# Distance attention with one position product per table slice, for queries and keys together

## The chip, the cores and the metric

One core of a Trainium2 chip runs the whole program. The metric is device time in microseconds (us) of one execution. Before the change the median of three runs is 4277.99 us (4274.96 to 4281.38).

## The reference

Activations of shape (8, 512, 128) go through one layer: an attention whose weights are sigmoids of sums of sines ("wave"), a mixture of experts, a second attention with relative positions ("distance"), and the mixture of experts again. Each has a layer norm ahead of it and a residual around it. Only the distance attention is changed. It has 16 heads of 8 dimensions:

```python
scores = jnp.einsum('bqhd,bkhd->bhqk', q, k) / math.sqrt(HEAD_DIM)
distance = pos_q[:, None] - pos_q[None, :]
pos_emb = dist_emb[MAX_POS - 1 + distance]
scores = scores + jnp.einsum('bqhd,qkd->bhqk', q, pos_emb)
scores = scores + jnp.einsum('bkhd,qkd->bhqk', k, pos_emb)
probs = jax.nn.softmax(scores, axis=-1)
ctx = jnp.einsum('bhqk,bkhd->bqhd', probs, v)
```

The two position terms depend on a query and on the distance, and on a key and on the distance. Both take their embedding from one table.

## The kernel before

The stages run one after the other, each a block with a barrier at its end: projections and wave attention, experts, the projections of the second attention (`project_block`, layer b), `distance_attention` (L1511), experts, output. `project_block` splits each fp32 number of q, k and of the table into three bf16 parts (h, m, l). A product then has six pairs of parts, laid out as 48 contraction rows: `LEFT` names the part of one factor in each group of 8 rows, `RIGHT` that of the other. Queries are stored by `LEFT`, keys by `RIGHT`. The table is stored twice: rising by `LEFT` for the keys' term and falling by `RIGHT` for the queries' term (L293 to L296).

`distance_attention` takes two batches at once, 32 batch-heads (`BH`). A *unit* u is a tile of 128 queries (q = u // 4) against a tile of 128 keys (kt = u % 4): 64 units. A row of partitions is a query or a key. Position work goes over *pairs* of positions: a window of 128 columns of the table is the weights (L1709), and the moving operand holds one even and one odd position, in rows 0 to 47 and 64 to 111, with zeros elsewhere, so that one matmul gives the terms of two positions with 32 batch-heads each, 64 columns. GpSimd lays out this operand (`spread`, L1655: `qb` from `qs`, `kb` from `ks`).

The steps of a unit, in the order of the list `unit_steps` (L1530), which all engines follow:

- `r1` x4: the queries' position term, with keys in the partitions, for 32 queries in each fill (16 matmuls, L1709). ACT copies each fill of 1024 columns from PSUM to the tile `r1` (L1785).
- `r2` x4: the keys' position term in the same manner, with queries in the partitions, into the tile `r2`.
- `c` x4 (`content`, L1714): for 8 batch-heads each, PE multiplies q by k (L1721) and adds the transposed `r1` (L1724). DVE adds `r2` and writes the scores `S` (L1822), then takes maxima (L1830). At kt 3 DVE also subtracts them (L1837).
- In a unit with kt 0 the work on the query tile before is woven in: `e` x16 (PE transposes `S`, L1733; ACT takes exponentials, L1794), `pv` (weights times values, L1749), `o` (outputs, L1758 and L1802).

All fills go through one ring of three PSUM slots, `psR`, of 1024 columns each (`RING`, `free_slot`): a fill waits until the engine that reads the fill three before it has taken it. The copies of `r2` wait for DVE's last add of the unit before (L1783); those of `r1` have no such wait. Content fill 0 waits for the last `r1` copy (L1717), and DVE's first add for the last `r2` copy (L1821). PE waits for the queries' spread at `r1`, for the keys' spread at `r2` (L1698, L1702). SP loads the keys of a unit after the content of the unit two before it (L1620), and GpSimd then spreads them.

Of the kernel before, what the change touches and what calls it, by code (L numbers as in the profile page):

```python
# [15 lines left out]
P = 128  # L16
# [21 lines left out]
LEFT = "hhmhlm"  # L38
RIGHT = "hmhlhm"
# [8 lines left out]
def build(nc, a):  # L48
    ctx = ExitStack()
    with ctx:  # L50
# [8 lines left out]
        dram["t_parts"] = nc.dram_tensor("t_parts", (NR, 2, WIN), BF16, kind="Internal").ap()  # L59
# [100 lines left out]
def project_block(nc, sb, ps, sem, layer, a, X, V, ident, mv, rstd, dram, params, bound):  # L160
# [10 lines left out]
    with ExitStack() as c:  # L171
# [26 lines left out]
        if wave:  # L198
            t_full = sb(c, "t_full", [HD, 2, WIN])
            t_rest = sb(c, "t_rest", [HD, 2, WIN])  # L200
            t_part = {w: sb(c, "t_" + w, [HD, 2, WIN], BF16) for w in "hml"}
# [40 lines left out]
        def _(sp):  # L242
# [40 lines left out]
            if wave:  # L283
                for b in range(2, B):
                    load_x(b)
                sp.wait_ge(t_clear, 1)
                sp.dma_start(t_full[:, 0, 0:WIN - 1], a["table_up"]).then_inc(t_loaded, 16)
                sp.dma_start(t_full[:, 1, 0:WIN - 1], a["table_down"]).then_inc(t_loaded, 16)
# [13 lines left out]
            if wave:  # L302
                sp.wait_ge(t_stored, 32 * len(LEFT))

# [122 lines left out]
        if wave:  # L427
            @block.gpsimd
            def _(pool):
# [5 lines left out]
                pool.wait_ge(t_loaded, 32)  # L435
# [17 lines left out]
        def _(act):  # L453
# [12 lines left out]
            def take_side(b, s):  # L466
# [1044 lines left out]
def distance_attention(nc, sb, ps, sem, a, X, ident, dram):  # L1511

    PAIRS = P // 2
# [5 lines left out]
    CH = 4  # L1521
    CP = P // CH
    HB = BH // 4
# [6 lines left out]
    def unit_steps(u):  # L1530
# [3 lines left out]
        if u < NU:  # L1534
            for k in range(CH):
                out.append(("r1", u, k))
        if kt == 0 and q:
            if u < NU:
                out += [("r2", u, k) for k in range(2)]
            for j in range(NPAIR):  # L1540
# [3 lines left out]
                if u < NU and j in (1, 3):  # L1544
                    out.append(("r2", u, 2 + j // 2))
# [8 lines left out]
        else:  # L1554
            out += [("r2", u, k) for k in range(CH)]
# [6 lines left out]
    by_act = {step: n + 1 for n, step in enumerate(s for s in fills if s[0] in ("r1", "r2", "e"))}  # L1562
    by_dve = {step: n + 1 for n, step in enumerate(s for s in fills if s[0] in ("c", "o"))}

    with ExitStack() as c:
        T = sb(c, "T", [ROWS, 2, WIN], BF16)
        qs = sb(c, "qs", [ROWS, 2, BH, P], BF16)
        ks = sb(c, "ks", [ROWS, 2, BH, P], BF16)
        qb = sb(c, "qb", [ROWS, 2, PAIRS, 2, BH], BF16)
        kb = sb(c, "kb", [ROWS, 2, PAIRS, 2, BH], BF16)  # L1570
        r1 = sb(c, "r1", [P, BH, P])
        r2 = sb(c, "r2", [P, BH, P])
# [32 lines left out]
        def _(sp):  # L1605
# [28 lines left out]
            for at in (0, ODD):  # L1634
                sp.dma_start(T[at:at + NR, :, at // ODD:WIN],
                             dram["t_parts"][:, :, 0:WIN - at // ODD]).then_inc(t_loaded, 16)
# [13 lines left out]
        def _(pool):  # L1650
# [9 lines left out]
            def spread_q(q):  # L1660
                pool.wait_ge(qs_loaded[q % 2], 32 * (q // 2 + 1))
                if q >= 2:
                    pool.wait_ge(filled, fill["r1", (q - 2) * QT + QT - 1, CH - 1] + 1)
                spread(qb[:, q % 2, :, :, :], qs[:, q % 2, :, :], qb_ready)

            def spread_k(u):
                pool.wait_ge(ks_loaded[u % 2], 32 * (u // 2 + 1))
                if u >= 2:
                    pool.wait_ge(filled, fill["r2", u - 2, CH - 1] + 1)
                spread(kb[:, u % 2, :, :, :], ks[:, u % 2, :, :], kb_ready)  # L1670

            pool.memset(kb[:], 0.0).then_inc(zeroed, 1)
# [8 lines left out]
        def _(pe):  # L1681
# [10 lines left out]
            def positions(kind, u, k):  # L1692
                q, kt = divmod(u, QT)
                qt = q % QT
                if kind == "r1":
                    src, way, w0 = qb[:, q % 2, :, :, :], 1, L - 1 + P * kt - P * qt
                    if k == 0:
                        pe.wait_ge(qb_ready, 2 * (q + 1))  # L1698
                else:
                    src, way, w0 = kb[:, u % 2, :, :, :], 0, L - 1 + P * qt - P * kt  # L1700
                    if k == 0:
                        pe.wait_ge(kb_ready, 2 * (u + 1))  # L1702
                n = fill[kind, u, k]
                slot = free_slot(n)
                for j in range(CP // 2):
                    pair = k * (CP // 2) + j
                    w = w0 - 2 * pair
                    out = slot[:, j // 8, :].rearrange("p (h n) -> p n h", h=BH)
                    mm = pe.matmul(out[:, 2 * (j % 8):2 * (j % 8) + 2, :], T[:, way, w:w + P],  # L1709
                                   src[:, pair, :, :], start=(j % 8 == 0), stop=True,  # L1710
# [3 lines left out]
            def content(u, k):  # L1714
                q = u // QT
                if k == 0:
                    pe.wait_ge(act_took, by_act["r1", u, CH - 1])  # L1717
# [5 lines left out]
                for j in range(HB):  # L1723
                    mm = pe.matmul(slot[:, j, :], r1[:, k * HB + j, :], ident[:], start=False, stop=True,  # L1724
# [39 lines left out]
            for kind, i, k in plan:  # L1764
                if kind in ("r1", "r2"):
                    positions(kind, i, k)
# [10 lines left out]
        def _(act):  # L1777

            def keep(kind, u, k):
                n = fill[kind, u, k]  # L1780
# [138 lines left out]
```

## Time and profile before

| | us |
|---|---|
| median of 3 runs | 4277.99 |
| the profiled execution, whole | 4281.09 |
| its span in the trace | 4279.3 |
| PE busy | 3602.2 (84%), 27092 matmuls |
| DVE busy | 3409.0 (80%) |
| ACT busy | 2868.0 (67%) |
| GpSimd (POOL) busy | 1271.6 (30%) |

The profile is of one execution. An engine's busy time counts its instructions from start to end, and those of PE overlap, so a mean duration of one matmul is longer than the distance between two. The order of time (the timeline) merges instructions of one line that follow each other, and gives in brackets how long the engine was idle before and what released it. The granted clock is 1.00 at 2.4 GHz and 0.50 at 1.2 GHz. The distance attention lies between 2624.4 and 3924.4 us.

### The profile page before, as it was taken

To read this page: it belongs to the slowest core of one execution; us is meant where nothing else is said; L and a number is where in the kernel's file an instruction comes from. 1 tells how busy PE (TensorE), PEld (TensorE's weight loads), DVE (VectorE), ACT (ScalarE), POOL (GpSimd) and SP (SyncE) were. 2 spreads that over 40 slices of the span, in tenths; PEclk is the share of its full clock that TensorE was granted. 3 is DMA by queue.
4 is the path that set the end of the run, shared out by engine and by line. 5 is a ranking of instruction groups with operands and counts; after the bars stand their busy time and mean duration, and the time that the engine had idled before them with its cause. 6 is when DMAs were issued, how large, how long until landed. Compare 5 with 4: busy or idle time off the path is not lost. (4 is left out here: it accounts for less than half of the span.)

```text
span 4279.3 us, 71834 instructions
## 1 busy us (share of the span) xinstructions
PE 3602.2 (84%) x27092; PEld 2304.4 (54%) x27092; DVE 3409.0 (80%) x4519; ACT 2868.0 (67%) x2433; POOL 1271.6 (30%) x918
## 2 busy tenths in 40 slices
PE   3799999999999999999658814999999999998890
PEld 2233333333333333333347814989989889987690
DVE  6899999999999999999465544777777777776662
ACT  3899999999999999999323313555565565654430
POOL 2111111112112121212003343544544544531245
PEclk8899999999999999999869957999999999998895
DMA  5000000000000000000221227222223223312022
GB/s 141 17 12 6 12 12 12 6 12 12 12 9 9 12 12 12 6 12 9 99 71 36 61 65 164 54 47 59 55 45 59 55 45 59 61 31 80 20 64 67
DMA packets 149707, 174.78 MB, mean 41 GB/s; under 512 B 63824, under 2 KB 124848, under 8 KB 141264
## 3 DMA queue, kind: packets, MB, share of 16 engines
q1 hardware_dynamic: 140752, 153.35, 15.5%
q0 software_dynamic: 8704, 17.84, 1.8%
q8 instruction: 186, 3.05, 0.3%
q14 instruction: 65, 0.53, 0.0%
HBM read 119.04 MB, written 52.10 MB: 40 GB/s over the span
## 5 line engine op out<-in xcount | busy, mean ns | idle before, releaser
L704 PE MATMUL psA<-wave,diag 128*128 128x512 f32 x3072 | 1445.5, 622 | 136.5 <-DVE score L860 86.7
L772 ACT ACTIVATE wave<-wave 128x2048 f32<-128x2048 int32 x640 | 1181.2, 1904 | 3.6 <-DVE wave L847 2.2
L704 PEld LDWEIGHTS psA<-wave,diag 128*128 128x128 f32 x3072 | 584.4, 197 | 897.5 <-issue 699.2
L1785 ACT COPY r<-psR 128x1024 f32<-128x1024 f32 x512 | 482.6, 1039 | 358.1 <-PE psR L1709 357.5
L641 POOL TENSOR_TENSOR diag<-ident,par 128x128 f32<-128x128 f32 x384 | 292.6, 788 | 1441.0 <-PE psA L704 1441.0
L1655 POOL COPY kb<-ks 48x2048 bf16<-48x2048 bf16 x128 | 486.4, 3800 | 638.2 <-DMA ks<-kb_parts 534.5
L822 DVE TENSOR_SCALAR wave<-s,par 128x2048 int32<-128x2048 int32 x480 | 612.1, 1275 | 0.0
L847 DVE TENSOR_SCALAR wave<-wave 128x2048 int32<-128x2048 int32 x512 | 609.3, 1215 | 0.0
L1822 DVE TENSOR_TENSOR S<-psR,r 128x1024 f32<-128x1024 f32 x256 | 313.5, 1225 | 290.1 <-PE psR L1724 272.0
L737 ACT ACTIVATE s<-psS,par 128x1024 int32<-128x1024 f32 x256 | 282.8, 1105 | 132.4 <-PE psS L667 132.4
L1794 ACT ACTIVATE W<-psR 128x1024 f32<-128x1024 f32 x256 | 252.2, 1040 | 150.7 <-PE psR L1733 150.7
L860 DVE SCALAR_TENSOR_TENSOR score<-wave,par,psA 128x1024 f32<-128x1024 f32 x256 | 317.7, 1272 | 39.2 <-PE psA L704 39.2
L860 DVE SCALAR_TENSOR_TENSOR score<-wave,par,score 128x1024 f32<-128x1024 f32 x256 | 316.4, 1275 | 0.0
L1733 PE MATMUL psR<-ident,S 128*128 128x128 f32 x2048 | 269.5, 289 | 48.6 <-DVE S L1837 47.6
L1837 DVE TENSOR_SCALAR S<-S,m 128x512 f32<-128x512 f32 x512 | 307.8, 674 | 2.3
L1830 DVE TENSOR_REDUCE mx<-S 128x8 f32<-128x1024 f32 x256 | 297.8, 1210 | 0.0
L1709 PE MATMUL psR<-qb,T 112*128 112x64 bf16 x4096 | 244.5, 248 | 41.3 <-POOL qb L1655 41.3
L1733 PEld LDWEIGHTS psR<-ident,S 128*128 128x128 f32 x2048 | 241.5, 149 | 66.7 <-DVE S L1837 56.5
L1724 PE MATMUL psR<-ident,r 128*128 128x128 f32 x2048 | 266.8, 273 | 0.0
L1709 PEld LDWEIGHTS psR<-qb,T 112*128 112x128 bf16 x4096 | 237.0, 126 | 45.1 <-issue 42.1
L1709 PE MATMUL psR<-kb,T 112*128 112x64 bf16 x4096 | 245.8, 247 | 17.2 <-POOL kb L1655 17.2
L1709 PEld LDWEIGHTS psR<-kb,T 112*128 112x128 bf16 x4096 | 233.5, 125 | 23.3 <-POOL kb L1655 19.9
(254 smaller groups left out, 4473.7 us busy)
## 6 DMA issues: line engine op xcount, KB each, us to landing
ks<-kb_parts SPq DMA_DIRECT2D x128, 384.0 KB, 5.9
qs<-qb_parts SPq DMA_DIRECT2D x32, 384.0 KB, 8.5
ys<-f_ys SPq DMA_DIRECT2D x36, 256.0 KB
wave_out<-og SPq DMA_DIRECT2D x33, 256.0 KB, 2.1
o<-wave_out SPq DMA_DIRECT2D x8, 1024.0 KB, 5.1
qp<-qa_parts SPq DMA_DIRECT2D x32, 192.0 KB, 3.5
kp<-ka_parts SPq DMA_DIRECT2D x32, 192.0 KB, 4.0
f_wu<-in_w_up SPq DMA_DIRECT2D x2, 2048.0 KB, 10.4
```

What stands on the lines that cost most here:

```text
L704: mm = pe.matmul(psA[:, kt, :], diag[:, h % 2, f, :], wave[:, h % 2, f, kt * L:(kt + 1) * L], start=(f == 0), stop=(f == PE_F - 1), skip_g ...
L772: act.activation(wave[:, h % 2, f, :], angle[:, h % 2, f, :], ACT.Sin, scale=float(TWO_PI / 2.0 ** 32)).then_inc(sine, 1)
L822: dve.tensor_scalar(angle[:, h % 2, f, :], src, scalar, par[:, u, row, h * NF + f:h * NF + f + 1], ALU.mult, ALU.add).then_inc(turned if f ...
L847: dve.tensor_scalar(angle[:, h % 2, f - 1, :], at, 32 - FRAC, None, ALU.logical_shift_left).then_inc(cut, 1)
L860: dve.scalar_tensor_tensor(out=score[:, u * HG + h, cols], in0=wave[:, h % 2, f, cols], scalar=par[:, u, 1, h * NF + f:h * NF + f + 1], in ...
L1655: pool.tensor_copy(dst[rows, :, odd, :], src[rows, :, :].rearrange("r h (n two) -> r n h two", two=2)[:, :, :, odd]).then_inc(ready, 1)
L1709: mm = pe.matmul(out[:, 2 * (j % 8):2 * (j % 8) + 2, :], T[:, way, w:w + P], src[:, pair, :, :], start=(j % 8 == 0), stop=True, skip_group ...
L1733: mm = pe.matmul(slot[:, i, kt * P:(kt + 1) * P], S[:, 2 * j + i, kt * P:(kt + 1) * P], ident[:], start=(kt == 0), stop=True, is_transpose ...
L1785: act.copy(dst[:, :, k * CP:(k + 1) * CP].rearrange("p h (a n) -> p a h n", a=2), psR[:, n % RING, :, :].rearrange("p a (h n) -> p a h n", ...
L1822: dve.tensor_tensor(S[:, hs, kt * P:(kt + 1) * P], psR[:, n % RING, :, :].rearrange("p a (h n) -> p (a h) n", n=P), r2[:, hs, :], ALU.add) ...
L1830: dve.tensor_reduce(mx[:, hs, kt], S[:, hs, kt * P:(kt + 1) * P], AX.X, ALU.max).then_inc(maxed, 1)
L1837: dve.tensor_scalar(S[:, h, :], S[:, h, :], m[:, h:h + 1], None, ALU.subtract).then_inc(shifted, 1)
```

## The change

- Within each tile of 128, layer b's queries are stored in reverse order (ACT reads the projection backwards). For a pair of positions, the query's term and the key's term then need the same window of the table, which is stored once, in its own order of parts, `TABLE`; `LEFT` and `RIGHT` are put in another order to fit it.
- `qb` and `kb` become one tile `qk` of four slots, and the tiles `r1` and `r2` one tile `r`. A position matmul has 128 columns: two queries and two keys for 32 batch-heads. There are 64 in a unit, for 128.
- Position steps are one kind, `r`, eight to a unit, of eight matmuls each. A fill has 1024 columns as before: 8 queries and 8 keys in each half. ACT's copy writes runs of 8 elements instead of 16, in both halves of `r`.
- Every copy waits for DVE's last add of the unit before. Content fill 0 waits for the last of all eight copies. Position fill 0 waits for the spreads of queries and keys.
- The context of a tile is turned back by reading `psO` in reverse when it is taken (L1802).

```diff
-LEFT = "hhmhlm"
-RIGHT = "hmhlhm"
+LEFT = "hhhmml"
+RIGHT = "mhlhmh"
+TABLE = "mlhmhh"
...
-                    for way, order in enumerate((LEFT, RIGHT)):
-                        for r, w in enumerate(order):
-                            sp.dma_start(dram["t_parts"][r * HD:(r + 1) * HD, way, :],
-                                         t_part[w][:, way, :]).then_inc(t_stored, 16)
+                    for r, w in enumerate(TABLE):
+                        sp.dma_start(dram["t_parts"][r * HD:(r + 1) * HD, :], t_part[w][:]).then_inc(t_stored, 16)
...
-                    act.activation(full[s][:, u, :], psQ[:, u, :], ACT.Identity, bias=qbias[:],
+                    queries = psQ[:, u, :].rearrange("p (t n) -> p t n", n=P)
+                    act.activation(full[s][:, u, :].rearrange("p (t n) -> p t n", n=P),
+                                   queries if wave else queries[:, :, ::-1], ACT.Identity, bias=qbias[:],
...
-    CH = 4
+    CH = 8
     CP = P // CH
+    HALF = CP // 2
...
         if u < NU:
-            for k in range(CH):
-                out.append(("r1", u, k))
+            out += [("r", u, k) for k in range(CH - 2 if kt == 0 and q else CH)]
         if kt == 0 and q:
-            if u < NU:
-                out += [("r2", u, k) for k in range(2)]
             for j in range(NPAIR):
...
                 if u < NU and j in (1, 3):
-                    out.append(("r2", u, 2 + j // 2))
+                    out.append(("r", u, CH - 2 + j // 2))
...
-            def positions(kind, u, k):
+            def positions(u, k):
                 q, kt = divmod(u, QT)
...
+                mine, theirs = q % 2, 2 + u % 2
+                w0 = L - 1 + P * (kt - q % QT) - (P - 1)
+                if k == 0:
+                    pe.wait_ge(qb_ready, 2 * (q + 1))
+                    pe.wait_ge(kb_ready, 2 * (u + 1))
+                slot = free_slot(fill["r", u, k])
+                for j in range(HALF):
+                    pair = k * HALF + j
+                    w, n = w0 + 2 * pair, 2 * j % HALF
+                    out = slot[:, 2 * j // HALF, :].rearrange("p (s h n) -> p s n h", s=2, h=BH)
+                    mm = pe.matmul(out[:, :, n:n + 2, :], T[:, w:w + P],
+                                   qk[:, mine:theirs + 1:theirs - mine, pair, :, :], start=(n == 0), stop=True,
                                    skip_group_check=True)
                 mm.then_inc(filled, 1)
 
             def content(u, k):
                 q = u // QT
                 if k == 0:
-                    pe.wait_ge(act_took, by_act["r1", u, CH - 1])
+                    pe.wait_ge(act_took, by_act["r", u, CH - 1])
...
-            def keep(kind, u, k):
-                n = fill[kind, u, k]
+            def keep(u, k):
+                n = fill["r", u, k]
                 act.wait_ge(filled, n + 1)
-                if kind == "r2" and u:
+                if u:
                     act.wait_ge(dve_took, by_dve["c", u - 1, 3])
-                dst = r1 if kind == "r1" else r2
-                act.copy(dst[:, :, k * CP:(k + 1) * CP].rearrange("p h (a n) -> p a h n", a=2),
-                         psR[:, n % RING, :, :].rearrange("p a (h n) -> p a h n", h=BH)).then_inc(act_took, 1)
+                act.copy(r[:, :, :, k * CP:(k + 1) * CP].rearrange("p s h (a n) -> p a (s h) n", a=2),
+                         psR[:, n % RING, :, :].rearrange("p a (m n) -> p a m n", n=HALF)).then_inc(act_took, 1)
...
-                act.copy(oS[:], psO[:, i, :, :].rearrange("p g n -> p (g n)")).then_inc(o_taken, 1)
+                act.copy(oS[:].rearrange("p (g n) -> p g n", g=GPB), psO[:, i, :, ::-1]).then_inc(o_taken, 1)
```

## Rows read from the trace of the kernel before

**Rows 1.** Busy time by stretch; the header names the columns.
```profile
core 0: us, PE busy (x) PEld busy (x) DVE busy (x) ACT busy (x) POOL busy (x), PEclk, DMA share, GB/s
2624.40:3924.40 1300.00, 1214.73 (x18560) 1150.28 (x18560) 959.62 (x1191) 746.67 (x801) 615.12 (x161) 0.97 0.27 53
```

**Rows 2.** Order of time in one plain unit: start, duration, engine, line.
```profile
2657.91 3.67 PEld L1709 LDWEIGHTS psR<-qb,T 112*128 112x128 bf16 x64
...
2659.11 7.43 ACT L1785 COPY r<-psR 128x1024 f32<-128x1024 f32 x8 [5.12 <-PE psR L1709]
...
2665.02 7.65 POOL L1655 COPY kb<-ks 48x2048 bf16<-48x2048 bf16 x2 [8.25 <-DMA ks<-kb_parts]
2665.09 0.52 PEld L1721 LDWEIGHTS psR<-ks,qs 112*128 112x128 bf16 x8
...
2665.56 0.86 PEld L1724 LDWEIGHTS psR<-ident,r 128*128 128x128 f32 x8
...
2666.69 5.20 DVE L1822 TENSOR_TENSOR S<-psR,r 128x1024 f32<-128x1024 f32 x4 [2.74 <-PE psR L1724]
...
2670.36 1.72 PEld L1709 LDWEIGHTS psR<-qb,T 112*128 112x128 bf16 x29
```

**Rows 3.** Order of time in a kt 0 unit and at the start of the next.
```profile
3023.60 9.75 DVE L1837 TENSOR_SCALAR S<-S,m 128x512 f32<-128x512 f32 x8
...
3031.03 3.68 PE L1733 MATMUL psR<-ident,S 128*128 128x128 f32 x16 [2.97 <-DVE S L1837]
...
3042.32 1.97 PE L1733 MATMUL psR<-ident,S 128*128 128x128 f32 x16
...
3059.37 7.57 ACT L1785 COPY r<-psR 128x1024 f32<-128x1024 f32 x8 [3.42 <-PE psR L1709]
...
3065.56 0.64 PE L1721 MATMUL psR<-ks,qs 112*128 112x128 bf16 x8
```

**Rows 4.** The page's groups of instructions: busy, mean ns of one, idle before.
```profile
L1785 ACT COPY r<-psR 128x1024 f32<-128x1024 f32 x512 | 482.6, 1039 | 358.1 <-PE psR L1709 357.5
...
L1794 ACT ACTIVATE W<-psR 128x1024 f32<-128x1024 f32 x256 | 252.2, 1040 | 150.7 <-PE psR L1733 150.7
```

**Rows 5.** Order of time at the stage's end: ACT's last exponentials, then PE.
```profile
3918.71 1.94 ACT L1794 ACTIVATE W<-psR 128x1024 f32<-128x1024 f32 x2 [0.95 <-PE psR L1733]
...
3920.70 0.78 PEld L1749 LDWEIGHTS psDO<-W,Vb 128*9 128x9 f32 x32 [0.45 <-ACT W L1794]
```

**Rows 6.** Order of time in a kt 3 unit: the keys' position matmuls.
```profile
3087.91 3.75 PE L1709 MATMUL psR<-kb,T 112*128 112x64 bf16 x64 [0.83 <-POOL kb L1655]
```

**Rows 7.** Order of time in unit 0: the first position matmuls of queries and of keys.
```profile
2641.76 6.48 PE L1709 MATMUL psR<-qb,T 112*128 112x64 bf16 x64 [41.27 <-POOL qb L1655]
...
2649.12 3.75 PE L1709 MATMUL psR<-kb,T 112*128 112x64 bf16 x64 [0.88 <-POOL kb L1655]
```

**Rows 8.** Busy time in stretches of 2 us, columns as in rows 1.
```profile
3028.00:3030.00 2.00, 0.06 (x2) 0.00 (x0) 2.00 (x1) 1.01 (x1) 2.00 (x1) 0.96 0.00 0
3030.00:3032.00 2.00, 0.97 (x5) 0.97 (x6) 2.00 (x4) 0.00 (x0) 0.69 (x1) 0.50 0.00 0
...
3036.00:3038.00 2.00, 2.00 (x25) 1.58 (x18) 2.00 (x7) 0.33 (x1) 0.00 (x0) 0.83 0.00 0
```

**Rows 9.** The same in two other kt 0 units.
```profile
2710.00:2712.00 2.00, 0.22 (x4) 0.05 (x1) 2.00 (x1) 1.01 (x1) 1.90 (x1) 1.00 0.00 0
2712.00:2714.00 2.00, 1.76 (x9) 1.76 (x10) 2.00 (x6) 0.00 (x0) 0.00 (x0) 0.60 0.00 0
2714.00:2716.00 2.00, 2.00 (x21) 1.64 (x23) 1.93 (x5) 1.20 (x2) 0.00 (x0) 0.54 0.00 0
...
3188.00:3190.00 2.00, 0.59 (x11) 0.42 (x8) 2.00 (x1) 1.01 (x1) 2.00 (x1) 1.00 0.00 0
3190.00:3192.00 2.00, 0.54 (x5) 0.54 (x6) 2.00 (x3) 0.00 (x0) 1.12 (x1) 1.00 0.00 0
```

**Rows 10.** Order of time in the first projections: issues of the table's stores.
```profile
95.14 0.82 SPq L295 DMA_DIRECT2D t_parts<-t_h  x2
```

More of the change, by code:

```diff
@@ L198, in project_block @@
         if wave:
-            t_full = sb(c, "t_full", [HD, 2, WIN])
-            t_rest = sb(c, "t_rest", [HD, 2, WIN])
-            t_part = {w: sb(c, "t_" + w, [HD, 2, WIN], BF16) for w in "hml"}
+            t_full = sb(c, "t_full", [HD, WIN])
+            t_rest = sb(c, "t_rest", [HD, WIN])
+            t_part = {w: sb(c, "t_" + w, [HD, WIN], BF16) for w in "hml"}
         psT = ps(c, layer + "_psT", [P, 2, L])
@@ L286, in _ @@
                 sp.wait_ge(t_clear, 1)
-                sp.dma_start(t_full[:, 0, 0:WIN - 1], a["table_up"]).then_inc(t_loaded, 16)
-                sp.dma_start(t_full[:, 1, 0:WIN - 1], a["table_down"]).then_inc(t_loaded, 16)
+                sp.dma_start(t_full[:, 0:WIN - 1], a["table"]).then_inc(t_loaded, 16)
             for b in range(B):
@@ L302, in _ @@
             if wave:
-                sp.wait_ge(t_stored, 32 * len(LEFT))
+                sp.wait_ge(t_stored, 16 * len(TABLE))
         @block.vector
@@ L1554, in unit_steps @@
         else:
-            out += [("r2", u, k) for k in range(CH)]
             out += [("c", u, k) for k in range(4)]
@@ L1561, in distance_attention @@
     fill = {step: n for n, step in enumerate(fills)}
-    by_act = {step: n + 1 for n, step in enumerate(s for s in fills if s[0] in ("r1", "r2", "e"))}
+    by_act = {step: n + 1 for n, step in enumerate(s for s in fills if s[0] in ("r", "e"))}
     by_dve = {step: n + 1 for n, step in enumerate(s for s in fills if s[0] in ("c", "o"))}
     with ExitStack() as c:
-        T = sb(c, "T", [ROWS, 2, WIN], BF16)
+        T = sb(c, "T", [ROWS, WIN], BF16)
         qs = sb(c, "qs", [ROWS, 2, BH, P], BF16)
         ks = sb(c, "ks", [ROWS, 2, BH, P], BF16)
[L1569 to L1572, printed above, removed]
+        qk = sb(c, "qk", [ROWS, 4, PAIRS, 2, BH], BF16)
+        r = sb(c, "r", [P, 2, BH, P])
         S = sb(c, "S", [P, BH, L])
@@ L1662, in spread_q @@
                 if q >= 2:
-                    pool.wait_ge(filled, fill["r1", (q - 2) * QT + QT - 1, CH - 1] + 1)
-                spread(qb[:, q % 2, :, :, :], qs[:, q % 2, :, :], qb_ready)
+                    pool.wait_ge(filled, fill["r", (q - 2) * QT + QT - 1, CH - 1] + 1)
+                spread(qk[:, q % 2, :, :, :], qs[:, q % 2, :, :], qb_ready)
             def spread_k(u):
@@ L1668, in spread_k @@
                 if u >= 2:
-                    pool.wait_ge(filled, fill["r2", u - 2, CH - 1] + 1)
-                spread(kb[:, u % 2, :, :, :], ks[:, u % 2, :, :], kb_ready)
-            pool.memset(kb[:], 0.0).then_inc(zeroed, 1)
+                    pool.wait_ge(filled, fill["r", u - 2, CH - 1] + 1)
+                spread(qk[:, 2 + u % 2, :, :, :], ks[:, u % 2, :, :], kb_ready)
+            pool.memset(qk[:, 2:4], 0.0).then_inc(zeroed, 1)
             pool.wait_ge(zeroed, 2)
@@ L1690, in free_slot @@
                 return psR[:, n % RING, :, :]
-            def positions(kind, u, k):
+            def positions(u, k):
                 q, kt = divmod(u, QT)
[L1694 to L1702, printed above, removed]
-                n = fill[kind, u, k]
[L1704 to L1710, printed above, removed]
+                mine, theirs = q % 2, 2 + u % 2
[10 more added lines that the diff above has]
+                                   qk[:, mine:theirs + 1:theirs - mine, pair, :, :], start=(n == 0), stop=True,
                                    skip_group_check=True)
@@ L1723, in content @@
                 for j in range(HB):
-                    mm = pe.matmul(slot[:, j, :], r1[:, k * HB + j, :], ident[:], start=False, stop=True,
+                    mm = pe.matmul(slot[:, j, :], r[:, 0, k * HB + j, :], ident[:], start=False, stop=True,
                                    is_transpose=True, skip_group_check=True)
@@ L1764, in _ @@
             for kind, i, k in plan:
-                if kind in ("r1", "r2"):
-                    positions(kind, i, k)
+                if kind == "r":
+                    positions(i, k)
                 elif kind == "c":
@@ L1903 @@
         "w_sh_down": x["L0_ffn_W_sh_down"].reshape(HT, P, D).transpose(1, 0, 2),
-        "table_up": table,
-        "table_down": table[:, ::-1],
+        "table": table[:, ::-1],
     }
```

19 lines of the change are left out of this document (9 added, 10 removed).

## The prediction

> **What bounds the kernel now.** I read the busy table by stage first [rows 1]. The distance attention takes 1300 of the 4279.3 us of the span and is the only stage that the change rewrites; TensorE (PE) is busy for 93% of it, VectorE (DVE) for 74%, ScalarE (ACT) for 57%. That share invites the conclusion that halving the position matmuls pays. So I went to the order of time of one unit [rows 2]. The reader should see there that a plain unit (kt 1 to 3) has a period of 2670.36 - 2657.91 = 12.45 us: 128 position matmuls in 7.18 us (eight fills of 0.90), then the four content fills in 5.27. Beside it run the eight ACT copies in 7.43 us, 0.92 from one to the next. ACT is thus a little slower than the PE fills that feed it: the position part has two limits that lie on each other, and only PE's is halved. What keeps PE at 93% is overlap: ACT copies of the new unit start at +1.2 while DVE still adds the old one (to 2671.89, or +1.53), and PE begins content fill 0 at +7.18, while ACT is still at its last copies (to +8.63).
>
> The fourth kind of unit (kt 0) also holds the exponentials of the tile before. There I looked for the wait that ends last [rows 3]: DVE's eight subtractions stretch to 9.75 us from 3023.60, while GpSimd copies keys (it is busy throughout the first row of [rows 8]), and PE stands idle for 2.97 us until 3031.03.
>
> **The change, part by part.**
>
> *Position matmuls.* 8192 of 64 columns become 4096 of 128. The spacing now is 7.18/128 = 56 ns, and eight content matmuls of 128 columns with a weight load of the same width start in the 0.47 us before the eight transposes do (the content fill of 1.33 less 0.86) [rows 2], so I take 58 ns each and 0.46 us a fill in place of 0.90. PE loses 3.5 us of work in each of 64 units, 225 in all. This is worth nothing by itself, as the copies stay eight of 1024 elements a unit.
>
> *Copies.* The runs written get shorter (8 elements for 16). Runs of 16 take 1039 ns and a whole row without breaks takes 1042 in the exponentials [rows 4], so the pattern has no price between those two: I take zero. Ends: a gain is excluded by that same pair, a loss of up to 5% (0.4 us a unit, 19 in all) I leave in the range as my estimate.
>
> *Three waits in a ring.* First, every copy writes the common tile r with both parts, so now copy 0 too waits for DVE's last add of the unit before; only copies of r2 did. Behind it on ACT stand all eight copies, and PE, which has three slots, waits for them. Second, content fill 0 waits for the last copy (it waited for r1's fourth alone). Behind it on PE the whole content phase is queued, and DVE's adds wait for that. Third, DVE's adds wait for fills as before. So one unit is now a closed chain, last add to last add: eight copies 7.43, handing over 0.05 (as PE starts 0.05 after an exponential's end [rows 5]), content fill 0 from 2665.09 to DVE's start at 2666.69, 1.60, four adds 5.20 [rows 2], handing over 0.05. That is 14.33 us against 12.45: +1.88. PE's halved fills lie beside the copies and do not enter.
>
> - kt 2, 16 units: 16 x 1.88 = 30.
> - kt 1, 15 units: before, copies ran until 3059.37 + 7.57 = 3066.94 but content began at 3065.56 [rows 3]: +1.4, 21; the first one +1.9.
> - kt 3, 16 units: before, PE waited about 1 us for the spread keys in the middle (0.83 in the row shown) [rows 6], which the longer unit takes up: +0.9 each, 14.
>
> Together 67.
>
> *The keys' wait is moved forward.* Position fill 0 now waits for both spreads. The keys' copies begin 7.1 us after the content two units back and take 7.65 [rows 2], ready at +14.8, against two units' distance less the work, +14.3 for a plain unit: 0.5 late, hidden behind the wait on DVE (1.53) except at kt 3, where GpSimd has the queries' spread in between: +0.5 x 16 = 8 us, but only if units stay at 14.3. In unit 0 nothing hides it: PE began at 2641.76 and would begin at 2649.12 [rows 7]; first fill about 1.1, copies 7.43, so content at 2657.7 for 2652.7: +5.
>
> *Units kt 0.* The front part (six fills, two exponentials and so on) is paced by ACT already and starts 0.4 later; PE's idle 2.97 us before 3031.03 [rows 3] absorbs it, since DVE and the key spread set that moment. After it nothing changes. I take 0; ends -1 and +1.5 us each, -15 to +23.
>
> *TensorE's clock.* This is the term I am least sure of. In a new plain unit, PE works 0.46 of each 0.92 us while it waits for slots, and after the eighth fill it stands for 2.3 us (fill 7 can start when copy 4 has left, about +6.35, and ends at +6.8; content starts at +9.15). Rows of before show what such stretches do: in the stop of 2.97 us the clock fell, from 2.4 to 1.2 GHz, 0.50 granted until 3036.7, some 6.8 us [rows 8]; in a stop of 2.0 us it fell for about 3.4; in one of 2.9 us, it did not [rows 9]. The new stops are of that size, every unit has one, and each comes out of some 5 us at half work, which none of the rows has. So I expect a fall in nearly every unit. At 1.2 GHz, 16 transposes took 3.68 us for 1.97 [rows 3], so a low stretch costs 0.47 of what it overlaps of the content phase. Overlaps of 3.4 (the short stretch wholly in it) to 5.7 (the long one less the rest of the stop) cost 1.6 to 2.7; earlier starts less. I take 2.3 for 49 units: 113. Ends: 0 (clock holds), and 5.27 x 0.87 = 4.6 a unit, 225, where the whole content phase runs low.
>
> *Small things.* Six table stores fewer at 0.41 from a queue that issues back to back [rows 10]: -2. The table's preparation on GpSimd is halved beside other work; reversed reads move no more elements: 0.
>
> **Sum**, against the profiled execution's 4281.1 us: +67 +5 -2 +113 = +183, 4464. The median of the runs shown lies 3 us lower, so 4461.
>
> **The rivals.**
> - *The clock holds.* For it: the one stop of 2.9 us that passed. Against: the stop of 2.0 us, shorter than the new ones, that did not pass. Waits alone: 67 + 8 + 5 - 2 = +78, 4356. The Trainium skill ("TensorE: Matmul & The Clock Gate", section "HAM oscillation — how this bites in real kernels") tells of falls at waits of some 3 to 5 us; by this the new 2.3 us would pass. The trace disagrees, with a fall at 2.0 [rows 9].
> - *Strided results slow the matmuls.* The new output strides are 32 bytes (64 before), and 128 columns could take twice the 56 ns that 64 took: 0.90 a fill. ACT's 0.92 still hides it; PE's stop shrinks to 1.8 us after full work, and the clock falls perhaps every second time: 70 + 8 of waits less overlap, + 56: about 4404. The Trainium skill ("SBUF — State Buffer", on cachelines) says that any non-contiguous PSUM pattern slows matmuls significantly; no row of before shows such a matmul limited by its columns.
> - *The clock stays low through the content phase:* +70 + 225, about 4573. Against: after both falls it came back within 6.8 us of work.
> - *Not slower.* The chain costs nothing if the copies are short: 8 x spacing + 6.9 equals 12.45 at a spacing of 0.69 us. It would need ACT's 0.92 to be the pace of PE's fills. Against: the fills come at 0.90, so ACT falls behind them and the pace is its own. With copies at 0.46, the keys' ring takes over (14.8 until the spread is ready, then some 9.5 of fills, copies and content, for two units: 12.15 each): -0.3 x 48 and the 1 us at kt 3, about 4255. That the matmul count does not fall at all is no case; the diff says it plainly.
>
> **How the numbers follow.** Forecast 0.62, own range 4415 to 4510; clock holds 0.14; strided 0.12; all content low 0.07; not slower 0.05. The range goes from just under the clock-holds time, 4345, to the forecast's upper end, 4510, and leaves out the last two and a little of the first. About 0.2% is what a measurement can tell from no change, 9 us: faster 0.03, same 0.02, slower 0.95.
>
> **What would show it.** In the new trace: plain units of 16 to 17 us (14.3 to 14.9 if the clock holds); position matmuls 4096, eight in 0.46 us; ACT copies still 0.92 apart, the first one released by DVE's add; PE at content fill 0 waiting on ACT for about 2.3 us; DVE waiting for PE; granted clock well under the 0.97 of this stage; kt 0 units near 42 us. I am wrong at the root if copies start before DVE's last add or run clearly faster than 0.92, and wrong in size if the granted clock stays at 1.00 or the kt 0 units move by more than 1.5 us.

## The result and the profile after

The changed kernel takes 4344.47 us (median of 4 runs, 4340.63 to 4353.54) against 4279.68 (4274.96 to 4283.68): a ratio of 1.0155, 95% interval 1.0136 to 1.0174, 65 us slower. The prediction said 4461, in a range from 4345 to 4510. The sign was right, the size almost three times too large, and the time is half a microsecond outside the range.

The two costly groups of the position part, from the page of the changed kernel (busy, mean ns of one, idle before):

```profile
L1777 ACT COPY r<-psR 128x1024 f32<-128x1024 f32 x512 | 481.0, 1045 | 444.5 <-PE psR L1702 251.1
...
L1702 PE MATMUL psR<-qk,T 112*128 112x128 bf16 x4096 | 469.7, 314 | 63.6 <-POOL qk L1653 45.5
```

ACT's copies are what they were in [rows 4]. The matmuls are halved in number, but their busy time is not: 469.7 us, where the two groups before came to about 490. Next the order of time from the last adds of a kt 1 unit on, through kt 2, which answers to [rows 2]:

```profile
3082.30 5.21 DVE L1814 TENSOR_TENSOR S<-psR,r 128x1024 f32<-128x1024 f32 x4 [3.92 <-PE psR L1717]
...
3086.47 7.15 PE L1702 MATMUL psR<-qk,T 112*128 112x128 bf16 x64 [0.23 <-issue]
...
3087.59 7.43 ACT L1777 COPY r<-psR 128x1024 f32<-128x1024 f32 x8 [6.89 <-PE psR L1702]
...
3095.07 0.62 PE L1714 MATMUL psR<-ks,qs 112*128 112x128 bf16 x8 [1.46 <-ACT r L1777]
...
3096.61 5.20 DVE L1814 TENSOR_TENSOR S<-psR,r 128x1024 f32<-128x1024 f32 x4 [4.60 <-PE psR L1717]
...
3101.67 7.15 PE L1702 MATMUL psR<-qk,T 112*128 112x128 bf16 x64 [1.12 <-issue]
```

The reader should see the ring: adds end at 3087.51, copies start at 3087.59 and end at 3095.02, content starts at 3095.07, adds start at 3096.61 and again last 5.20: from add to add 14.31 us. But the 64 matmuls take 7.15 us, as the 128 did (7.18), not half; PE stands for 1.46 us, not 2.3. The last row is the wait for the spread keys at kt 3 (the spread ends just before it). And the clock holds through that stop (columns as in [rows 1]):

```profile
3092.00:3094.00 2.00, 1.62 (x15) 1.33 (x13) 0.01 (x1) 2.00 (x4) 1.94 (x2) 1.00 0.00 0
3094.00:3096.00 2.00, 0.93 (x13) 0.93 (x14) 0.00 (x0) 1.02 (x2) 2.00 (x1) 1.00 0.00 0
```

The unit kt 0, which answers to [rows 3], still has its stretched subtractions and its stop, here without a fall of the clock:

```profile
3039.43 7.67 POOL L1653 COPY qk<-ks 48x2048 bf16<-48x2048 bf16 x2 [7.83 <-DMA ks<-kb_parts]
...
3039.73 10.03 DVE L1829 TENSOR_SCALAR S<-S,m 128x512 f32<-128x512 f32 x8
...
3047.44 1.97 PE L1726 MATMUL psR<-ident,S 128*128 128x128 f32 x16 [3.03 <-DVE S L1829]
```

In another kt 0 unit of the same profile the clock does fall at such a stop (order of time, then busy time):

```profile
3130.94 3.45 PE L1726 MATMUL psR<-ident,S 128*128 128x128 f32 x15 [3.26 <-DVE S L1829]
...
3130.00:3132.00 2.00, 1.06 (x5) 1.06 (x6) 2.00 (x5) 0.00 (x0) 0.60 (x1) 0.71 0.00 0
```

Counted over the clock records of the whole profile, it fell in 8 of the 15 kt 0 units behind the first (11 of 15 in the kernel before) and in none of the 48 plain ones.

For all that follows I took, from each trace, the time from the end of DVE's last add of one unit to the end of its last add in the next, over all 64 units of each profile. For kt 0 that is 15 units, for the others 16. Means in us, and the median of the runs:

| kernel | kt 1 | kt 2 | kt 3 | kt 0 | whole kernel |
|---|---|---|---|---|---|
| before | 13.02 | 12.46 | 13.64 | 40.59 | 4279.7 |
| changed | 14.45 | 14.39 | 14.98 | 40.15 | 4344.5 |

From it the difference of the two profiled spans, 63.0 us, adds up: kt 1 +22.9, kt 2 +31.0, kt 3 +21.4, kt 0 -6.5, unit 0 +7.3, and -12.1 before the stage begins (2612.3 for 2624.4); -1.0 remains behind it.

That -12.1 was not in my sum. It begins in the very first stage. The kernel before, then the changed kernel, where GpSimd prepares the table beside DVE's normalisation:

```profile
15.02 12.52 DVE L338 TENSOR_SCALAR a_xn<-X,mv,rstd 128x128 f32<-128x128 f32 x8
15.86 5.51 POOL L436 TENSOR_SCALAR t_full<-t_full 8x2048 f32<-8x2048 f32 x1 [12.52 <-DMA t_full<-in_table_down]
```

```profile
14.94 2.85 POOL L434 TENSOR_SCALAR t_full<-t_full 8x1024 f32<-8x1024 f32 x1 [12.45 <-DMA t_full<-in_table]
...
16.05 6.21 DVE L336 TENSOR_SCALAR a_xn<-X,mv,rstd 128x128 f32<-128x128 f32 x8
```

### The profile page after: what moved, and what is told of

It reads as the page before. It is cut to its first block and busy times, and to the rows that moved or that the text cites. A ratio compares the mean times of both kernels' runs of the same rounds, so it can differ in the third digit from the quotient of the medians.

```text
span 4342.3 us, 63839 instructions
## 1 busy us (share of the span) xinstructions
PE 3591.7 (83%) x22996; PEld 2264.5 (52%) x22996; DVE 3403.1 (78%) x4519; ACT 2865.8 (66%) x2433; POOL 1257.6 (29%) x918
## 5 line engine op out<-in xcount | busy, mean ns | idle before, releaser
L1777 ACT COPY r<-psR 128x1024 f32<-128x1024 f32 x512 | 481.0, 1045 | 444.5 <-PE psR L1702 251.1
L1653 POOL COPY qk<-ks 48x2048 bf16<-48x2048 bf16 x128 | 482.1, 3766 | 717.9 <-DMA ks<-kb_parts 647.1
L1702 PE MATMUL psR<-qk,T 112*128 112x128 bf16 x4096 | 469.7, 314 | 63.6 <-POOL qk L1653 45.5
L1702 PEld LDWEIGHTS psR<-qk,T 112*128 112x128 bf16 x4096 | 435.7, 136 | 87.5 <-issue 74.0
L1726 PEld LDWEIGHTS psR<-ident,S 128*128 128x128 f32 x2048 | 229.8, 144 | 75.4 <-DVE S L1829 61.1
L754 ACT ACTIVATE score<-score 128x2048 f32<-128x2048 f32 x132 | 241.4, 1899 | 6.1 <-DVE score L860 5.7
L679 PE MATMUL psO<-score,Vg 128*9 128x512 f32 x1056 | 238.1, 593 | 7.0 <-ACT score L754 7.0
```

Of the source, the lines that this page charges most:

```text
L1653: pool.tensor_copy(dst[rows, :, odd, :], src[rows, :, :].rearrange("r h (n two) -> r n h two", two=2)[:, :, :, odd]).then_inc(ready, 1)
L1702: mm = pe.matmul(out[:, :, n:n + 2, :], T[:, w:w + P], qk[:, mine:theirs + 1:theirs - mine, pair, :, :], start=(n == 0), stop=True, skip_g ...
L1726: mm = pe.matmul(slot[:, i, kt * P:(kt + 1) * P], S[:, 2 * j + i, kt * P:(kt + 1) * P], ident[:], start=(kt == 0), stop=True, is_transpose ...
L1777: act.copy(r[:, :, :, k * CP:(k + 1) * CP].rearrange("p s h (a n) -> p a (s h) n", a=2), psR[:, n % RING, :, :].rearrange("p a (m n) -> p ...
```

## The experiments

My theory after the result had four parts: the three waits form a ring that costs the same whatever the matmuls do; the matmuls did not get faster because their results are strided, and this kept PE busy and the clock up; were they fast, the forecast's fall of the clock would come; and the single table gains about 8 us at the start. All but one of the kernels were timed in three rounds, beside runs of the kernel before on the same chip (their medians are 4282.9, 4287.7 and 4285.6 for the three groups of runs). A ratio is taken within a group; these medians and the 4279.68 above lie up to 8 us apart, and a difference between kernels of two groups can be off by as much.

### The waits alone

`b_three_waits`, the kernel before with

```diff
-                    pe.wait_ge(act_took, by_act["r1", u, CH - 1])
+                    pe.wait_ge(act_took, by_act["r2", u, CH - 1])
...
-                if kind == "r2" and u:
+                if u:
...
                         pe.wait_ge(qb_ready, 2 * (q + 1))
+                        pe.wait_ge(kb_ready, 2 * (u + 1))
```

> The kernel before with its two separate products and its two tables, and only the three waits of the change added: every copy waits for DVE's last add, content fill 0 waits for the last copy, position fill 0 waits for the spread keys. Theory (the loss is the ring of waits, whatever the matmuls do): plain units go from 12.45 to 14.3 us, all in all +75 to +85 us, about 4360. Rival (the loss is in the merged matmuls or in the clock): within 15 us of the kernel before, about 4280.

Measured: 4364.5 us, ratio 1.0195 (1.0165 to 1.0225). The order of time has the same chain, from add to add in 14.35 us, beside the old matmuls (the sixty-four for the keys follow those shown):

```profile
3100.41 5.21 DVE L1821 TENSOR_TENSOR S<-psR,r 128x1024 f32<-128x1024 f32 x4 [3.94 <-PE psR L1723]
...
3104.65 3.73 PE L1708 MATMUL psR<-qb,T 112*128 112x64 bf16 x64 [0.30 <-issue]
...
3105.74 7.43 ACT L1784 COPY r<-psR 128x1024 f32<-128x1024 f32 x8 [6.93 <-PE psR L1708]
...
3113.22 0.62 PE L1720 MATMUL psR<-ks,qs 112*128 112x128 bf16 x8 [1.26 <-ACT r L1784]
...
3114.76 5.21 DVE L1821 TENSOR_TENSOR S<-psR,r 128x1024 f32<-128x1024 f32 x4 [4.64 <-PE psR L1723]
```

Units: kt 1 14.47, kt 2 14.38, kt 3 15.09, kt 0 40.36, those of the changed kernel within 0.25 us, with 128 matmuls of 64 columns in each. So the ring is the whole loss of the change within the stage, and merging the products itself gives the stage nothing. The kernel is 20 us slower than the changed one, most of it at the start: its first unit ends at 2669.0 us, that of the changed kernel at 2654.7.

`b_content_wait` has the first of the three edits alone.

> The kernel before with one wait added: content fill 0 waits for the last of all eight copies. Theory: the copies still start 1.2 us into the unit, end at 8.63, and content of 5.27 follows: 13.95 us a plain unit, +1.5, about +65 to +72 in all, 4350. So this wait carries most of the loss and the wait on DVE the rest. Rival (the two waits cost only together, as a ring): under +20 us.

4336.2 us, ratio 1.0123 (1.0095 to 1.015): +53, less than the 65 to 72 expected. kt 2 takes 13.89, for 13.95 expected, and kt 1 14.44. Less than expected came of kt 3, 13.89: its wait for keys in mid-unit, about 1 us before, disappears in the longer unit, which I had forgotten here though the prediction says it.

`b_copy_wait` has the second edit alone.

> The kernel before with one wait added: all eight copies wait for DVE's last add, as the second four did. Theory: the ring is then copies 7.43, a hand-over, four adds 5.20, 12.7 us against 12.45, so about +13 us, 4295. Rival (the wait costs its full lateness of the first copy, 0.35 us in every unit, or nothing): +22 or 0.

4278.3 us, ratio 0.9989 (0.9977 to 1.0001): nothing, where +13 was expected. The order of time shows the short ring, with copies released by DVE and DVE released by the copies:

```profile
3064.84 7.43 ACT L1785 COPY r<-psR 128x1024 f32<-128x1024 f32 x8 [5.47 <-DVE S L1822]
...
3072.36 4.94 DVE L1822 TENSOR_TENSOR S<-psR,r 128x1024 f32<-128x1024 f32 x4 [3.11 <-ACT r L1785]
...
3077.39 7.57 ACT L1785 COPY r<-psR 128x1024 f32<-128x1024 f32 x8 [5.13 <-DVE S L1822]
```

It has a period of 12.55, not 12.73, since the first content fill lay ready and the adds then take 4.94. 0.10 us a unit, and kt 0 came out 0.9 shorter in this profile; the whole is within noise. The wait of the copies costs only where content waits for the copies too: there content starts 9.1 us after the content before it has ended (14.35 less 5.27) instead of 8.6 (13.89 less 5.27), and a unit takes 14.3 instead of 13.9. The third wait, for the keys, was not run alone.

### The matmuls and the clock

`a_flat_nsh`, the changed kernel with

```diff
-                    out = slot[:, 2 * j // HALF, :].rearrange("p (s h n) -> p s n h", s=2, h=BH)
-                    mm = pe.matmul(out[:, :, n:n + 2, :], T[:, w:w + P],
-                                   qk[:, mine:theirs + 1:theirs - mine, pair, :, :], start=(n == 0), stop=True,
+                    out = slot[:, 2 * j // HALF, P * (j % 4):P * (j % 4 + 1)].rearrange("p (n s h) -> p n s h", s=2, h=BH)
+                    mm = pe.matmul(out, T[:, w:w + P],
+                                   qk[:, mine:theirs + 1:theirs - mine, pair, :, :].rearrange("p s n h -> p n s h"),
+                                   start=(n == 0), stop=True,
...
-                act.copy(r[:, :, :, k * CP:(k + 1) * CP].rearrange("p s h (a n) -> p a (s h) n", a=2),
-                         psR[:, n % RING, :, :].rearrange("p a (m n) -> p a m n", n=HALF)).then_inc(act_took, 1)
+                act.copy(r[:, :, :, k * CP:(k + 1) * CP].rearrange("p s h c -> p (s h) c"),
+                         psR[:, n % RING, :, :].rearrange("p a (c m) -> p m (a c)", c=8)).then_inc(act_took, 1)
```

> The changed kernel with each position matmul writing 128 adjacent PSUM columns and reading its operand in runs of 32 adjacent elements, as the changed kernel does; ACT's copy reads single columns 256 bytes apart in PSUM. Theory (strides limit the matmul, on either side: 117 ns with the strided result, 125 ns with the strided operand): eight take about 0.47 us, 58 ns each. Rival (128 columns of such a product cost 117 ns anyhow): they stay at 0.94. On the clock: with fast fills PE works half of the position phase; by the prediction's term the granted clock falls in most units and costs 1.6 to 2.7 us each, 4400 to 4460; if it holds, 4330 to 4345.

4465.8 us, ratio 1.0423 (1.0403 to 1.0442). Faster matmuls made the kernel 121 us slower. Page, order of time of a kt 1 unit, and its busy time in stretches of 2 us:

```profile
L1702 PE MATMUL psR<-qk,T 112*128 112x128 bf16 x4096 | 342.4, 237 | 145.1 <-ACT r L1778 71.2
```

```profile
3115.66 7.43 ACT L1778 COPY r<-psR 128x1024 f32<-128x1024 f32 x8 [3.40 <-DVE S L1815]
...
3119.48 0.62 PE L1702 MATMUL psR<-qk,T 112*128 112x128 bf16 x8 [0.30 <-ACT r L1778]
3120.39 0.62 PE L1702 MATMUL psR<-qk,T 112*128 112x128 bf16 x8 [0.30 <-ACT r L1778]
...
3123.14 1.03 PE L1715 MATMUL psR<-ks,qs 112*128 112x128 bf16 x8 [2.13 <-ACT r L1778]
3123.97 1.91 PE L1718 MATMUL psR<-ident,r 128*128 128x128 f32 x8
```

```profile
3120.00:3122.00 2.00, 0.72 (x10) 0.45 (x8) 0.90 (x1) 2.00 (x4) 0.61 (x1) 1.00 0.00 0
3122.00:3124.00 2.00, 0.86 (x9) 0.86 (x10) 0.00 (x0) 1.09 (x2) 2.00 (x1) 0.58 0.00 0
3124.00:3126.00 2.00, 2.00 (x14) 1.94 (x13) 0.08 (x1) 0.00 (x0) 1.94 (x2) 0.50 0.00 0
```

Eight matmuls last 0.62 us with 237 ns for one, so they start about 55 ns apart ((0.62 - 0.237) / 7; the mean of 237 holds matmuls at both clocks, and where the granted clock is 1.00 the starts in the trace lie 56 ns apart); in the changed kernel 64 last 7.15 with 0.314, so 109 ns apart ((7.15 - 0.314) / 63). This is nearly a clean test of the result's stride: the operand is read in runs of 32 elements, where the changed kernel reads runs of 64 (the expectation says 32 for both), so its reading is no easier here. Everything the forecast had drawn is here: fills of half length, PE waiting for slots between them, a stop of 2.13 us, the clock falling to 0.50 (1.2 GHz), and the content phase begun at half speed, its eight transposes lasting 1.91 us for 1.04. But the stop is not what the fall needs. In the next unit, kt 2, the clock is down before the stop of 1.72 us, which begins at 3138.59 (busy time, then order of time):

```profile
3135.00:3137.00 2.00, 1.65 (x20) 1.21 (x18) 2.00 (x2) 2.00 (x3) 1.69 (x1) 0.74 0.64 107
3137.00:3139.00 2.00, 1.60 (x15) 1.18 (x12) 0.25 (x1) 2.00 (x3) 0.61 (x1) 0.50 0.05 8
...
3140.31 1.03 PE L1715 MATMUL psR<-ks,qs 112*128 112x128 bf16 x8 [1.72 <-ACT r L1778]
```

By the clock records it fell in all 48 plain units, and in 30 of them 2.6 to 2.7 us before the stop began, in the middle of the half-empty fills. The granted clock between 2640 and 3950 us is 0.82, for 0.99 in the changed kernel. Units: kt 1 17.08, kt 2 17.09, kt 3 17.08, so about 2.7 us of a kt 1 or kt 2 unit go to the clock (17.09 less the changed kernel's 14.39). ACT, which here picks single columns 256 bytes apart, is as fast as ever: 7.43 for eight.

`a_flat_shn` makes the result adjacent in another order, [s, h, n], so that the operand is what is read in steps.

> The changed kernel with each position matmul writing 128 adjacent PSUM columns instead of columns 32 bytes apart; the operand is then read in steps of 64 bytes and ACT's copy reads PSUM in pairs of columns. If the stride of the result is what makes eight matmuls take 0.94 us, they take about 0.46 here, PE stands for some 2.3 us in each unit, and, by the term for the clock in the prediction, the granted clock falls in most units: 1.6 to 2.7 us each, 4420 to 4470. Rival on the clock (it holds at half work too): the time of the changed kernel less a few us, 4335 to 4345. Rival on the matmul (the 128 columns themselves or the operand's reading limit it): eight stay at about 0.9 us and nothing changes.

4406.8 us, ratio 1.0281 (1.025 to 1.0312). Matmuls start 124 ns apart, slower than with the strided result, from one fill in a kt 0 unit, (1.15 - 0.285) / 7:

```profile
3061.49 1.15 PE L1702 MATMUL psR<-qk,T 112*128 112x128 bf16 x8
...
3107.05 8.05 PE L1702 MATMUL psR<-qk,T 112*128 112x128 bf16 x64
```

So this order does not test the result's stride by itself, as I had meant, and the expectation's choice between result and operand was put wrongly: both hurt, and only with both sides in runs do the matmuls run at 55 ns. The two limits differ in kind. By the starts in the traces, matmuls with the strided result go from 109 to 213 ns where the granted clock is 0.50 (28 distances), those of `a_flat_nsh` from 56 to 107 (491), but those with the strided operand stay at 123 (95). The clock fell here in 30 of the 48 plain units (16.1 to 17.9 us for those, 14.5 for nearly all the rest), although PE hardly stood before the content (1.10 us) and shows as busy throughout. What the clock answered to here is open.

`a_flat_twice` is `a_flat_nsh` with each position matmul made twice:

```diff
+                    for _ in range(2):
+                        mm = pe.matmul(out, T[:, w:w + P],
...
+                                       start=True, stop=True,
```

> a_flat_nsh with every position matmul made twice into the same place (the second overwrites the first), so a fill of fast matmuls lasts 0.93 us again, as in the changed kernel, and PE has no half-empty position phase. If it is PE's idle share there that lets the clock fall, the granted clock returns to 0.98 or more in the stage and plain units to 14.3 us: 4335 to 4350, some 120 us less than a_flat_nsh by doing more work. Rival (the clock answers to something else, such as the pattern of addresses): it stays at 0.82 and 17.1 us a unit, 4450 to 4480.

4349.6 us, ratio 1.0147 (1.0123 to 1.017), and the clock of the same stretch is back:

```profile
2640.00:3950.00 1310.00, 1183.50 (x17976) 1107.98 (x17976) 917.95 (x1129) 720.71 (x775) 588.29 (x156) 0.98 0.26 49
```

Units of 14.47, 14.41, 15.04 and 40.31, the changed kernel's. Doing 4096 useless matmuls saved 116 us. Addresses, copies and results are those of `a_flat_nsh` (every matmul now starts its result anew, so that the second overwrites the first); PE's empty share in the position phase is gone, and the clock falls in none of the 48 plain units. So in `a_flat_nsh` the fall belongs to the idle time of fast fills and not to the addresses. The stops before the content got shorter too (1.24 to 1.68 us, for 1.72 or 2.13), but the falls that began ahead of them, and the stops of up to 1.70 us that passed in the changed kernel, speak against the stop. That the changed kernel was spared by its slow matmuls follows as far as this goes; slow matmuls alone are no safeguard, as `a_flat_shn` shows.

### The two halves, and the start

`a_separate` keeps the reversed queries and the one table, with the steps, tiles and waits of the kernel before.

> The changed kernel's reversed queries, its one table and its halved table preparation, but the two products kept apart, with the steps, tiles and waits of the kernel before. Theory: this half of the change gains 8 us at the start of the kernel (6 stores at 0.34 and less work of GpSimd beside DVE) and changes nothing later: about 4270. Rival: the 8 us seen at the start are noise or come from elsewhere: 4278 to 4282.

4270.0 us, ratio 0.9971 (0.9958 to 0.9984): 12.9 us faster. Its plain units take what those before do (13.02, 12.45, 13.46). This half is a gain, and the loss comes with the merged product, through its waits.

`a_wide_table` is the changed kernel with `t_full`, `t_rest` and the `t_part` tiles at twice their width, the second half unused.

> The changed kernel with GpSimd's table preparation at the old width of 2048 columns (half of it unused), stores as in the changed kernel. Theory: GpSimd's work stops DVE's normalisation beside it, so its eight instructions take about 12.5 us again (6.2 in the changed kernel, 12.5 before) and the wave attention begins some 5 us later, at 111 us for 105.8. Rival (the start's gain comes from the order of the parts or the stores): it begins at 105.8 still.

One run took 4367 us. DVE's normalisation is stretched again, further than expected (seven of its eight instructions last 19.6 us, where 12.5 was expected for all):

```profile
15.14 19.62 DVE L336 TENSOR_SCALAR a_xn<-X,mv,rstd 128x128 f32<-128x128 f32 x7
15.16 5.41 POOL L434 TENSOR_SCALAR t_full<-t_full 8x2048 f32<-8x2048 f32 x1 [11.82 <-DMA t_full<-in_table]
...
32.79 1.88 POOL L444 CAST t_l<-t_rest 8x2048 bf16<-8x2048 f32 x1
```

The wave attention's first product starts at 117.2 us (111 expected). In the twelve other profiles it starts at 101.9 to 108.2 where the table is narrow (eight kernels) and at 114.2 to 121.6 where it is wide (four): the two groups don't overlap, and the stores removed are about 2 us of it, by the prediction's estimate. The stores are those of the changed kernel here, so GpSimd's work is the cause of most of it. The Trainium skill ("SBUF — State Buffer", section "Who interferes with whom") has this as an exclusive lock: the loser of the port pair that DVE and GpSimd share waits for the whole instruction, and a DVE `tensor_scalar` is among the operations that can contend. The trace of the kernel before agrees: there, DVE instructions with a median of 340 ns reach 5408, beside a GpSimd instruction of 5.51 us.

### Against the rings that are left

`a_content_split`, the changed kernel with the wait of content fill 0 moved behind its eight products of q and k:

```diff
-                if k == 0:
-                    pe.wait_ge(act_took, by_act["r", u, CH - 1])
                 slot = free_slot(fill["c", u, k]).rearrange("p a (h n) -> p (a h) n", n=P)
...
+                if k == 0:
+                    pe.wait_ge(act_took, by_act["r", u, CH - 1])
                 for j in range(HB):
                     mm = pe.matmul(slot[:, j, :], r[:, 0, k * HB + j, :], ident[:], start=False, stop=True,
```

> The changed kernel with content fill 0 waiting for the last copy behind its eight products of q and k instead of before them. By the ring of waits, 0.46 us leaves the chain of each plain unit (14.31 to 13.85): 48 x 0.46 = 22 us, about 4322. Rival (another wait takes over at once, the keys' spread at kt 3 or DVE's maxima): under 10 us less.

4346.5 us, ratio 1.0147 (1.0123 to 1.0171): no gain, the rival. kt 1 went to 14.04 as the ring says, but kt 2 took 14.15, kt 3 15.08 and kt 0 40.67 instead of 40.15. The position fills of a kt 3 unit now wait longer for the spread keys:

```profile
3091.39 7.15 PE L1702 MATMUL psR<-qk,T 112*128 112x128 bf16 x64 [1.56 <-issue]
...
3099.94 1.09 PE L1717 MATMUL psR<-ident,r 128*128 128x128 f32 x8 [0.96 <-ACT r L1777]
```

The second ring, keys loaded after the content two units back and spread over 14.8 us, lies just under the first, and kt 0 units scatter.

`a_late_keys`, the changed kernel with GpSimd kept off DVE's subtractions:

```diff
                     pool.wait_ge(filled, fill["r", u - 2, CH - 1] + 1)
+                if u % QT == 1 and u > 1:
+                    pool.wait_ge(shifted, u // QT * BH)
```

> The changed kernel, and in units with kt 0 GpSimd's spread of the next keys waits until DVE has made all its subtractions. Theory (that spread stops DVE, 10 us for 3.3, and PE's idle 3 us with the fall of the clock behind it come from there): kt 0 units go from 40.2 to about 37 us, the clock stays at 1.00 in them, 45 to 60 us less: about 4290. Rival (the subtractions themselves set the pace, or the spread is then late for the next unit): 4340 to 4350.

4284.4 us, ratio 0.9995 (0.9982 to 1.0008), 60 less than the changed kernel. kt 0 units take 36.19 us for 40.15, and nearly all of them the same 36.1. The subtractions keep their length and the spread comes behind them:

```profile
3034.46 3.26 DVE L1831 TENSOR_SCALAR S<-S,m 128x512 f32<-128x512 f32 x8
...
3037.87 7.68 POOL L1653 COPY qk<-ks 48x2048 bf16<-48x2048 bf16 x2 [20.61 <-DVE S L1831]
```

The clock falls in none of the 15 kt 0 units, for 8 in the changed kernel; it fell in three kt 2 units instead.

`s_late_both` puts that wait on `a_separate`, and moves the queries' spread:

```diff
-                if u % QT == 2 and u // QT + 1 < NQ:
+                if u % QT == 3 and u // QT + 1 < NQ:
                     spread_q(u // QT + 1)
```

> The kernel with one table and separate products (a_separate), with the late spread of keys of a_late_keys, and the queries' spread moved from behind the keys of kt 2 to behind those of kt 3, where it no longer delays them. Theory: kt 0 units 3.5 us shorter, kt 3 units 1 us shorter: 4270 - 53 - 15, about 4200, a kernel faster than both. Rival: kt 0 units then wait for the keys' spread that the queries' spread pushes back: 4215 to 4230.

4203.6 us, ratio 0.9818 (0.9793 to 0.9843), the fastest here and faster than both kernels. The two moves were not run one by one on this kernel. kt 3 units take 12.46, kt 0 units 37.94. Its kt 0 units gain 2.7 us, less than the 3.5 expected. In one of them the spread waits for DVE, whose subtractions keep their 3.26 us:

```profile
3000.43 3.26 DVE L1839 TENSOR_SCALAR S<-S,m 128x512 f32<-128x512 f32 x8
...
3003.84 7.70 POOL L1655 COPY kb<-ks 48x2048 bf16<-48x2048 bf16 x2 [17.16 <-DVE S L1839]
```

## The prediction against the runs, point by point

- **What bounds the kernel.** Right. The copies kept their pace of 0.92 us, and with PE's work cut or not the ring gives the period.
- **Position matmuls, 58 ns each: wrong, the step that failed.** They start 109 ns apart. I took the price of a matmul with adjacent columns (the content's) for one with results 32 bytes apart. This, and not the waits, is what made the forecast 117 us too high: the 113 us for the clock were built on it. The rival had the number (0.90 a fill; 7.15 / 8 = 0.89), and the Trainium skill's sentence on PSUM in "SBUF — State Buffer" that I quoted beside it spoke for it; `a_flat_nsh` shows it right, at 55 ns against 109. I gave the rival 0.12 since no row of before was limited by columns. That was no reason against it: 64 columns in 56 ns allow up to 0.88 ns a column, and this end of the bound was the true one.
- **Copies at no price.** Right: 1045 ns for 1039.
- **The ring of waits, +1.88 a plain unit.** Right: 14.31 against 14.33. kt 1 +22.9 (predicted 22.9), kt 2 +31 (30), and `b_three_waits` shows that they need nothing else of the change.
- **The keys' wait.** Right in kind: kt 3 +21.4, with 14 + 8 predicted where the clock holds, and unit 0 +7.3 for +5, its first matmuls being slower.
- **Units kt 0 at 0.** -6.5 in all, within the -15 to +23 given; in the profile of before such units run from 38.7 to 42.0 us. The gain goes with the clock, though no run separates them: in these 15 units the clock was at 0.50 for 27 us in all, for 55 before.
- **The clock, +113, measured 0: the term rested on a premise that did not hold.** With fast fills the fall came in every plain unit and cost about 2.7 us for the 2.3 taken, 121 us in all (`a_flat_nsh`, 4466 us, for 4461 predicted; so close by luck in part, as the start's unseen gain and the clock's higher price cancel). What I had half wrong is the place: I priced the stop before the content, and in 30 of 48 units the fall came ahead of it, in the half-empty fills. In the changed kernel PE is busy through the position phase and stands for 1.36 to 1.70 us, and the stage's clock is 0.99. The term depended on the first one: fills of 0.46 and an idle PE were one assumption, and I gave the pair 0.62 as if it were one fact. In the strided rival, the case that came, I kept half of the falls: 56 us too many. Without them it would have read 4348, near the 4344 measured, in part by luck too: the start and the kt 0 units gave back what it did not foresee.
- **The start, -2.** Mis-sized: -12.1, mostly GpSimd's halved table work beside DVE, which I called hidden. It was hidden from GpSimd's side only. Before's own rows had shown the same collision in the kt 0 units [rows 3], and I didn't ask where else the two meet.
- **The range.** It ended at 4345 because I took the waits' 78 for the least that could be lost. The unseen gain at the start and that of the kt 0 units put the truth half a microsecond below it.

## What to carry to other kernels

Merging matmuls saved nothing here, where a copy of the same data already had the pace, and each wait that the shared tile brings has to be followed around until it closes: of the waits run alone, content's cost 53 us and the copies' nothing, and the three together 82, a ring of 14.3 us out of an overlap of 12.45. Price a matmul by one with the same steps in its result and operand, and put the clock's price on the idle time that this very matmul leaves: here it turned the sign of a speed-up. And when DVE and GpSimd work side by side, look at the durations of the one while the other runs, before calling either hidden.

## What the runs showed of the hardware

- At the granted clock 1.00 a 128-column bf16 position matmul starts every 55 ns with adjacent result columns and operand runs of 32 elements; every 109 ns with each result column 32 bytes from the one written before it; and every 124 ns with an adjacent result and the operand read in steps of 64 bytes. At 0.50 the first two take 107 and 213 ns, and the third stays at 123. ACT, reading PSUM adjacent, in pairs or in single columns 256 bytes apart, needed 7.4 to 8.0 us for eight copies (8.0 where the fills came slower).
- Faster matmuls made the kernel 121 us slower, and useless ones, which filled the gaps, gave 116 back, by the granted clock (0.82, and 0.98 again). With fills that left PE idle for 0.30 us of every 0.92 or so by the profile, the clock fell in 48 of 48 plain units, in 30 of them before any longer stop; with full fills and stops of up to 1.70 us it fell in none. Stops of about 3 us in kt 0 units went either way: 8 of 15 brought a fall in the changed kernel, and the one of 3.03 us shown above did not, its transposes taking 1.97 us. With the operand read in steps it fell in 30 of 48, with PE shown busy; the reason is open.
- GpSimd beside DVE's `tensor_scalar` stretched single instructions of 340 ns to 5.4 us. Taking that one spread out of the subtractions' way was worth 60 us.
